# Edge features copied into step order during the first layer, and the one-hots of the weighted pass made by ACT

**Profile.** One profiled execution on the slowest core, in us unless ns is written; L12 is line 12 of the kernel. 1 busy time (PEld: TensorE's weight loads), 2 busy tenths in 40 slices (PEclk: granted clock), 3 DMA queues, 4 the chain that ended last, 5 costly groups with the idle time before them and its releaser, 6 DMA issues. The chain is left out here.

```text
span 5271.7 us, 88512 instructions
## 1 busy us (share of the span) xinstructions
PE 3800.8 (72%) x17756; PEld 2588.2 (49%) x17757; DVE 3392.0 (64%) x10134; ACT 1421.1 (27%) x3436; POOL 2917.2 (55%) x2917
## 2 busy tenths in 40 slices
PE   0377777777677777299979958998989893555554
PEld 0266666666334443155546635555555552444442
DVE  6688888888798888333231155544544455788878
ACT  0255555555244434000000012222222221000002
POOL 1477777777277777777200005777777771333334
PEclk9855566555688888599989965555555555999996
DMA  5577777777432232289866615666666663655540
GB/s 105 156 247 246 248 256 249 247 244 254 136 101 86 85 95 76 49 188 199 162 195 195 196 42 147 177 177 175 176 174 176 177 175 51 178 143 143 142 109 25
DMA packets 1058972, 843.61 MB, mean 160 GB/s; under 512 B 548005, under 2 KB 954134, under 8 KB 1045344
## 3 DMA queue, kind: packets, MB, share of 16 engines
q1 hardware_dynamic: 786956, 597.53, 38.3%
q0 software_dynamic: 98096, 176.73, 13.2%
q10 hardware_dynamic: 173844, 68.53, 5.4%
HBM read 601.40 MB, written 167.28 MB: 146 GB/s over the span
## 5 line engine op out<-in xcount | busy, mean ns | idle before, releaser
L2249 POOL DMA_INDIRECT ring<-xl_rows,idx x896 | 895.9, 1000 | 930.6 <-DVE idx L2328 656.3
L413 POOL DMA_INDIRECT ringa<-x_sign_pos,idxa x880 | 864.3, 982 | 301.7 <-issue 295.0
L965 POOL DMA_INDIRECT edge_counts<-edge_cnt,places x832 | 827.3, 994 | 361.8 <-issue 272.0
L2321 PE MATMUL zps<-We,eaT 64*128 64x128 f32 x1792 | 711.1, 498 | 0.0
L2595 PE MATMUL ops<-val,hot 128*128 128x200 f32 x1792 | 367.3, 349 | 274.7 <-DVE out L2614 244.4
L2319 PE MATMUL zps<-xr,hotT 128*128 x2688 | 454.5, 302 | 147.7 <-ACT hotT L2301 107.8
L2351 DVE TENSOR_TENSOR z<-zps,ring 128x512 f32<-128x512 f32 x224 | 154.8, 691 | 607.8 <-PE zps L2321 492.0
L2321 PEld LDWEIGHTS zps<-We,eaT 64*128 64x128 f32 x1792 | 447.8, 309 | 164.3 <-issue 147.8
L2562 POOL TENSOR_TENSOR val<-rows,val 128x512 f32<-128x512 f32 x224 | 234.4, 1047 | 507.9 <-ACT val L2581 488.7
L498 PE MATMUL sela<-hota,endsa 128*128 128x128 f32 x1760 | 397.7, 397 | 134.9 <-ACT endsa L439 121.2
L1890 PE MATMUL pss<-x3s,mats 128*128 128x385 bf16 x2401 | 404.4, 330 | 99.6 <-DMA mats<-edge_counts 94.6
(11 more groups left out here) (363 smaller groups left out, 5999.0 us busy)
## 6 DMA issues: line engine op xcount, KB each, us to landing
edge_counts<-zeroa SPq DMA_DIRECT2D x55, 1568.0 KB
matd<-edge_counts SPq DMA_DIRECT2D x12, 6272.0 KB
keyb<-edge_keys SPq DMA_DIRECT2D x50, 1216.0 KB
dstb<-dst_in_tile SPq DMA_DIRECT2D x112, 512.0 KB
xl_of_steps<-ring SPq DMA_DIRECT2D x224, 256.0 KB
rows<-xl_of_steps SPq DMA_DIRECT2D x224, 256.0 KB
reseta<-resets SPq DMA_DIRECT2D x110, 512.0 KB
dstba<-dst_in_tile_bf ACTq DMA_DIRECT2D x112, 256.0 KB
```

The lines of the kernel that those rows point to most:

```text
L413: p.indirect_dma_start(out=ring[:, k, :], out_offset=None, in_=table, in_offset=bass.IndirectOffsetOnAxis(ap=idx[:, k:k + 1], axis=0)).the ...
L965: p.indirect_dma_start(out=g.M.rearrange("d s -> (d s)").unsqueeze(1), out_offset=bass.IndirectOffsetOnAxis(ap=g.place[:, c:c + 1], axis=0 ...
L2249: p.indirect_dma_start(out=ring[:, c, k, :], out_offset=None, in_=g.xl_rows[0:N, :], in_offset=bass.IndirectOffsetOnAxis(ap=idx[:, q * GS ...
L2321: ins = t.matmul(zk, eaT[:, c, k, :], g.We[:, :], start=False, stop=True)
```

**Timings so far.**

| what | us |
|---|---|
| time, median of 3 (lowest to highest) | 5280.05 (5276.89 to 5285.04) |
| the profiled execution: its time | 5273.39 |
| the profiled execution: its span | 5271.7 |
| busy over the span: PE, DVE, POOL, ACT | 3800.8, 3392.0, 2917.2, 1421.1 |
| first layer: SP's first transfer to the first matrix load of the next stage | 1409.1 to 2205.9 |
| first layer: SP's 50 key loads | 1419.0 to 2084.8 |
| first layer: SP waiting for DVE's counts before them | 631.1 in 48 waits |
| weighted pass: first to last matmul of the 224 groups | 4488.9 to 5116.8 |

**Task.**

```python
# layer 4, per edge e with source s and destination d
ee    = edge_attr @ We                       # edge_attr: [106250, 64]
score = att . leaky_relu(xl[s] + xr[d] + ee)
ex    = exp(score - segment_max(score, d)[d])
out   = segment_sum(ex / segment_sum(ex, d)[d] * xl[s], d)
# self loops: their features are the mean of edge_attr over the edges of each destination
loop_attr = segment_sum(edge_attr, d) / max(deg, 1)
```

**Modification.** A new table in DRAM holds the edge features in step order. During the first layer SP fills it, 36 copies of 32 KB in each turn from the second on and 32 after the last, DRAM to DRAM, with the edge tile of each step read into a register. The weighted pass loads a whole group of features with one transfer, issued by SP behind that of the rows. ACT makes the one-hots with an absolute difference for each step and one `Relu(1 - x)` for the group, in place of DVE's comparison; DVE only adds.

```diff
+def copy_attributes(s, g, a, regs, at, n):
+    for k in range(0, n, GS):
+        s.load(regs, g.t[0:1, bass.ds(at + k, GS)])
+        t = [s.snap(r, min_val=0, max_val=ET - 1) for r in regs]
+        for i in range(GS):
+            s.dma_start(g.ea[bass.ds(at + k + i, 1), :, :].rearrange("o p w -> o (p w)"),
+                        a["ea"][bass.ds(t[i], 1), :, :].rearrange("o p w -> o (p w)")).then_inc(g.s_copied, 16)
...
 # first_layer, SP, once a turn, behind the two key loads
+                regs = [s.alloc_register(f"tc{j}") for j in range(GS)]
+                EACH = 36
...
+                    if not isinstance(it, int):
+                        copy_attributes(s, g, a, regs, (it - 1) * EACH, EACH)
                 turns(s, body, HALF_TILES)
+                copy_attributes(s, g, a, regs, (HALF_TILES - 1) * EACH, SPX - (HALF_TILES - 1) * EACH)
...
 # dense_sum, SP, behind its last load
+                s.wait_ge(g.s_copied, 16 * SPX)
...
 # weighted_pass, SP, behind the load of the rows
+                        wait(s, s_o, G - NG + 1)
+                        s.dma_start(val[:, c, :, F + 2 * HEADS:FX],
+                                    g.ea[bass.ds(G * GS, GS), :, :].rearrange("k e f -> e k f")).then_inc(s_ea[c], 16)
...
 # weighted_pass, ACT
-                        s.load(regs, g.t[0:1, bass.ds(G * GS, GS)])
-                        t = [s.snap(r, min_val=0, max_val=ET - 1) for r in regs]
                         wait(s, s_o, G - NG + 1)
-                        for k in range(GS):
-                            s.dma_start(val[:, c, k, F + 2 * HEADS:FX], a["ea"][bass.ds(t[k], 1), :, :].rearrange("o p w -> p (o w)")
-                                        ).then_inc(s_ea[c], 16)
                         s.activation(val[:, c, :, F:F + 2 * HEADS], exm[:, GS * q:GS * (q + 1), :, bass.ds(it, 1)].rearrange("p c k o -> p c (k o)"),
                                      ACT.Copy).then_inc(s_ex, 1)
+                        wait(s, s_hot, G - 1)
+                        for k in range(GS):
+                            ins = s.activation(apart[:, q % 2, k * P:(k + 1) * P], g.iota_n[:, :], ACT.Abs, scale=-1.0,
+                                               bias=g.drel[:, bass.ds(G * GS + k, 1)])
+                        ins.then_inc(s_ap, 1)
+                        wait(s, s_ap, G + 1)
+                        s.activation(hot[:, c, :, :].rearrange("p k n -> p (k n)"), apart[:, q % 2, :], ACT.Relu,
+                                     scale=-1.0, bias=1.0).then_inc(s_hot, 1)
...
 # weighted_pass, DVE
-                        wait(v, s_o, G - NG + 1)
-                        v.tensor_tensor(hot[:, c, :, :], bc_mid(g.iota_n[:, :], GS),
-                                        bc_last(g.drel[:, bass.ds(G * GS, GS)], P), ALU.is_equal).then_inc(s_hot, 1)
-                        if not (isinstance(it, int) and q < 2):
-                            add(G - 2, (q - 2) % NG)
+                        add(it * NG3 + q, q % NG)
```

More of the change, by code:

```diff
@@ L967, in put_edges, with attributes_of_steps, _ @@
                              in_=g.cnt[:, c:c + 1], in_offset=None).then_inc(g.s_put[b % 2], 16)
+def copy_attributes(s, g, a, regs, at, n):
[5 more added lines that the diff above has]
+                        a["ea"][bass.ds(t[i], 1), :, :].rearrange("o p w -> o (p w)")).then_inc(g.s_copied, 16)
+def attributes_of_steps(nc, g, a):
+    with ExitStack() as ctx:
+        m = Memory(nc, ctx)
+        with nc.Block() as block:
+            @block.sync
+            def _(s):
+                regs = [s.alloc_register(f"tg{j}") for j in range(GS)]
+                with s.Fori(0, TURNS3) as it:
+                    copy_attributes(s, g, a, regs, it * U3, U3)
+                s.wait_ge(g.s_copied, 16 * SPX)
 def first_layer(nc, g, a):
@@ L2525, in weighted_pass @@
         s_r = [m.sem(f"s_r4{i}") for i in range(NG)]
+        apart = m.sb("apart4", [P, 2, GS * P])
         s_ea = [m.sem(f"s_ea4{i}") for i in range(NG)]
+        s_ap = m.sem("s_ap4")
         s_hot = m.sem("s_hot4")
@@ L2569, in _ @@
             def _(s):
-                regs = [s.alloc_register(f"t4{j}") for j in range(GS)]
                 def body(it):
@@ L2591, in body @@
                         wait(t, s_val, G + 1)
-                        t.wait_ge(s_ea[c], 64 * (slot(it, q) + 1))
+                        t.wait_ge(s_ea[c], 16 * (slot(it, q) + 1))
                         wait(t, s_out, (G - 1) * GS)
@@ L2618, in body @@
                     for q in range(NG3):
-                        G, c = it * NG3 + q, q % NG
-                        wait(v, s_o, G - NG + 1)
-                        v.tensor_tensor(hot[:, c, :, :], bc_mid(g.iota_n[:, :], GS),
-                                        bc_last(g.drel[:, bass.ds(G * GS, GS)], P), ALU.is_equal).then_inc(s_hot, 1)
-                        if not (isinstance(it, int) and q < 2):
-                            add(G - 2, (q - 2) % NG)
+                        add(it * NG3 + q, q % NG)
                 turns(v, body, TURNS3)
-                for b in (2, 1):
-                    add(TURNS3 * NG3 - b, NG - b)
 def node_tail(nc, g, a):
@@ L2941, in build @@
     g.rows = dram("xl_of_steps", (SPX, P, F))
+    g.ea = dram("edge_attr_of_steps", (SPX, P, DE))
     with ExitStack() as ctx:
@@ L2967, in build @@
             g.s_put = [m12.sem(f"s_put{i}") for i in range(2)]
+            g.s_copied = m12.sem("s_copied")
             with ExitStack() as c0:
@@ L2996, in build @@
                     add_sums(nc, g)
+                    attributes_of_steps(nc, g, a)
                 with nc.Else():
```

**Forecast.** The prediction took DVE, with ACT nearly as full, to bound the weighted pass, and ACT after the change. About 100 us gained there, less 10 us for first-layer risk, gave 5190 us, range 5140 to 5270.

**Effect.** The kernel now needs 1.3% more time.

The kernel became slower: 5350.72 us (median of 7, 5333.4 to 5356.82) against 5276.96 us of the kernel before (median of 8, 5270.44 to 5286.43; the three of the page before are among them), a ratio of 1.0131 with a 95% interval of 1.0115 to 1.0148. The profiled execution took 5340.86 us, with a span of 5339.1 us.

A forecast was written before the change was run, and what follows sets the result against it.

The forecast's parts named there:

- gain of 100 us in the weighted pass: Weighted pass: moving one-hots and transfer issuing off DVE and ACT saves 0.4 to 0.5 us a group, about 100 us.
- the risk in the first layer: First layer: SP's added copies might lengthen it; the slip was expected to be hidden, with 10 us counted.
- SP's time for the copies: First layer: 36 copies with nine register loads take SP 24 to 31 us a turn, from 2.46 us for four loads.
- the stretch of the turn: First layer: a turn of about 27 us grows by up to 2 us, some 45 us in all, if that.
- the cover at the end of the first layer: First layer's end: DVE, PE and ACT finish 62 us before POOL, whose puts end the layer, hiding the slip.
- adverse case: First layer: copies at nearly 1 us, turns about 37 us, 180 us beyond POOL, kernel about 5360 us; slower had 0.14.
- ACT was expected to be the limit: Weighted pass: ACT needs about 2.3 us a group with hand-overs, against DVE's about 2.0 to 2.2 us.
- the exposed register load: Weighted pass: DVE keeps the register load the one-hot used to cover; with the adds, about 2.0 to 2.2 us a group.
- ACT's three kinds of work: Weighted pass, each group: a 0.26 us copy, four activations at about 0.28 us each, and one of about 0.72 us.

The follow-up runs named there:

- run 190: Not a run: "run" is a verb here; after the change, against the kernel before, SP's last key load of the first layer came 190.4 us later.

**Why the prediction was wrong.**

The prediction was 5190 us, faster, with a range of 5140 to 5270; the kernel took 5350.72 us against 5276.96 us. The sum had two terms, a gain of 100 us in the weighted pass and 10 us for the risk in the first layer. The second term was the failure: the first layer lost 138 us. Of the first a third did not come: the weighted pass gained 68 us.

**The main cause: SP's time for issuing 36 copies a turn set the pace of the first layer.** The trace after has SP issuing copies for 33.63 us of every turn, without a wait in the middle of the layer, and a turn took 36.1 us where it took 28.2 before. With the copies alone, and the weighted pass of before, the kernel took 5415.73 us against 5274.9 us: +141 us. The change with the same bytes in nine copies of 128 KB a turn took 5206.8 us, 68 us less than before (it read four tiles that lie side by side, so its last layer sums the features of other edges). With the copies alone, but 256 bytes in each instead of 32 KB, the kernel took 5457.07 us, so the bytes are not what costs.

**The step that failed: SP's time for the copies, and the stretch of the turn made from it.** The prediction took 24 to 31 us for 36 copies with their nine register loads, from a transfer with one computed address (2.46 us for four), and a turn longer by up to 2 us. The trace after shows 33.63 us, and a turn longer by 7.9 us. The issuing instruction itself takes more, and there are more register instructions around it (engine and operation, how many, least, median and longest ns; from the rows by source line, all of SP):

```profile
L976 SPq MOVE edge_attr_of_steps<-in_ea x1760: 29/29/39, 1443.8 to 2336.3; - x196
L976 SPq DMA_DIRECT2D edge_attr_of_steps<-in_ea x896: 451/526/1042, 1444.0 to 2336.4; - x180
L976 SPq FUSED_REGOPS  x672: 37/64/89, 1444.7 to 2336.2; - x168
```

The instruction takes 0.526 us where that of the transfer which served as the measure takes 0.469 us, and three copies in a row took 2.13 us, so (2.13 - 0.53) / 2 = 0.80 us from one copy to the next, against (2.46 - 0.47) / 3 = 0.66 us there. Nine times four of these and a register load make the 33.63 us, 0.93 us a copy.

The stretch was too small even for the range beside it. SP's other instructions of a turn, the two key loads among them, took 36.1 - 33.63 = 2.5 us. With 31 us of copies its list would have been 33.5 us, 5.3 us over the turn of before and, as an estimate, some 127 us over 24 turns: twice the 62 us that were to hide it.

The Trainium skill, page "DMA: Bandwidth & Descriptors", section "Issuing engines are not separate DMA queues", says of issuing from several engines that it saves only the sequencer's time for initiating a transfer, which is usually small beside the transfer itself. No run here measures how long a copy itself took; beside the turn, which the page doesn't speak of, SP's issuing was 33.63 of 36.1 us.

**Why a few microseconds more were so dear.** The turn of before is 28.2 us in the middle of the layer (the prediction had 27). This row of the kernel before runs from the first to the end of the third of three key loads, two to a turn, and one takes 0.33 us:

```profile
1802.43 28.61 SPq L1069 DMA_DIRECT2D keyb<-edge_keys  x3
```

SP's own list for a turn is now 33.63 us of copies, 0.95 us for two key loads and some gaps, 36.1 us in all, longer than DVE's work. From then on DVE waits for keys, 199.8 us in all, and the key loads run 190 us late at the last one. The price starts only where SP's list outgrows the turn: with 20 copies a turn, alone, 18.2 us of issuing, the turn stayed at 28.2 us and the time at 5277.35 us, ratio 1.0008 (0.9998 to 1.0018).

**Right: the cover at the end of the first layer.** PE, DVE and ACT used to finish 62 us before POOL, and the prediction let a slip be hidden up to there. With the slip of about 195 us (860.3 us from first to last key load, 665.8 us before), 62 us were hidden; SP's last copies, which ended 6 us after the compute engines, added a little; 195 - 62 + 6 = 139 us. The next stage started 133.5 us later, and the layer's key loads had begun 4.1 us earlier, which makes 138 us. The prediction's own adverse case, nearly 1 us a copy and a turn of 37 us, has the mechanism that happened, at 0.93 us and 36.1 us. It got too little weight, since the range of a copy's cost stopped short of it. That its 5360 us came so near to 5350.72 us is in part luck: it set a loss of 180 us against a gain of 100 us, and the trace shows 138 against 68.

**Half right: the weighted pass.** The direction held, but the gain was 68 us and not 100. ACT was expected to be the limit, at 2.3 us a group. DVE stayed the limit, at 2.38 us: its four adds take 1.88 us, 1.86 before, and the load of four node tile numbers into registers ahead of them keeps it for another 0.50 us. That load is in the trace of the kernel before as well, at 0.343 us for the load and 0.120 us for the register operations behind it, but there it ran under the one-hots: a load of 0.34 us from 4803.50 us runs beside a one-hot of 0.97 us from 4803.52. After the change the load has only the last add of the group before to run under (5001.68 us, in an add from 5001.56 to 5001.92), and the next add starts at 5002.43 us. The rows of before by source line:

```profile
L2607 DVEq TENSOR_LOAD <-T x224: 339/343/362, 4487.4 to 5117.6; - x112
L2608 DVEq FUSED_REGOPS  x224: 120/120/148, 4487.8 to 5118.0; - x112
```

The prediction gave DVE 2.0 to 2.2 us a group, so the term that was sized wrongly is the exposed register load; ACT's three kinds of work came to 2.15 us (0.26, 1.26 and 0.63). A group fell from 2.76 to 2.40 us in the steady part, as the rows of one stretch show, before and after (464 and 533 matmuls, two to a step's product and eight to a group):

```profile
4800.00:4960.00 160.00, 94.05 (x464) 76.14 (x464) 132.52 (x290) 14.91 (x58) 60.72 (x58) 1.00 0.54 142
4800.00:4960.00 160.00, 107.55 (x533) 87.14 (x532) 95.90 (x266) 137.29 (x398) 70.03 (x67) 1.00 0.61 163
```

That is 0.36 x 224 = 81 us. The start of the pass gave some of it back: DVE waited 23.8 us in all for PE's products, against 17.1 before, and the longest of these waits, 22.2 us, fell where SP issued loads for the next stage (two of them held it for 9.02 and 12.16 us) ahead of the loads of the next groups. The kernel before has these loads too, with a longest wait of 10.2 us.

The Trainium skill, same page, section "Latency and other measured facts", gives a floor of about 600 ns for `tensor_load`, which is this register load. This case's trace doesn't agree: 0.343 us on DVE and 0.298 us on SP for four registers, and 0.5 us with the register operations around it.

What is not settled is why copies of 256 bytes cost 41 us more than those of 32 KB. The trace puts 35 us of it into the issuing instructions: the 896 took 509 us together against 474, most of them with the same 0.526 us, but 24 with over 1 us and up to 3.889 us. What held those is open.

**What to carry to other kernels.**

An engine that only issues transfers has a budget too: add up its instructions for one turn of the loop (here 0.93 us a copy, register loads included) and compare the sum with the turn, before its queue gets more work. Here 20 copies a turn cost nothing and 36 cost 141 us; by these sums the line lies near (28.2 - 2.5) / 0.93, about 27 copies a turn, an estimate, since nothing between 20 and 36 was run. When small copies with computed addresses are the load, what counts is how many are issued: 128 KB took SP no longer to issue than 32 KB. Fewer and larger copies need source tiles that lie side by side, though, and the tiles of four steps need not lie so: the 106250 edges fill 831 tiles, and there are 896 steps. And when work is taken off the limiting engine, look at what ran hidden under it: a register load under a one-hot became half a microsecond a group once the one-hot was gone.

**What the runs showed of the hardware that was not expected.**

- SP's time for issuing a DRAM-to-DRAM copy did not depend on its size: median 0.526 us for 256 bytes, 0.526 us for 32 KB and 0.521 us for 128 KB. With few bytes in each copy the issues were no faster; some were held for up to 3.889 us, and the series of 36 took 34.3 us and more against 33.63 us.
- The bytes of 36 x 32 KB a turn, copied in nine issues beside the key loads and POOL's puts, raised the traffic of the first layer from about 90 to 131 GB/s and did not lengthen the layer: the next stage began at 2203.7 us against 2205.9.
- DVE, which was waiting for them, used the keys 6.6 us after SP had begun to issue their load (1804.75 to 1811.37 us), for 1216 KB.
